# A vision block on one core: third FFN layer in its own buffer, query softmax in place, second norm applied by DVE, list of steps reordered

### Which function is being tuned?

```python
y = relu(batchnorm(conv1_w @ x)); wdyn = conv2_w @ y + conv2_b        # stage A
h = sum_k(patches_k(x) * wdyn_k).reshape(b, h*w, c)                   # stage A
x = layernorm(h)
z = layernorm(x) * ln1_g + ln1_b; xm = z @ Wx + bx                    # stage B
q = softmax(xm @ Wq, axis=-1); k = softmax(xm @ Wk, axis=-2)          # per head, rank 4
fx = (q @ (k.T @ (xm @ Wv))) @ Wo + bo + x
h2 = layernorm(fx) * ln2_g + ln2_b                                    # norm 2
h = h + gelu(h2 @ W1 + b1) @ W2 + b2 + fx                             # stage M
n = layernorm(h); a = relu(n @ Wi.T + bi)                             # norm 3, stage C
for l in range(2): a = relu(a @ Ws[l].T + bs[l] + a @ Wr[l, e].T + br[l, e] + a)   # e = route
out = h + a @ Wo.T + bo
```

### What was edited?

It does six things.

1. `hid_c` becomes a buffer of its own. To make room, `normed` holds half an image and is used for both halves in turn, `qT` holds half, the ring of expert weights has 3 places for 4, `z3T` doubles as the place of some setup constants, and a few small buffers are folded.
2. The logits are stored with all query columns ahead of all key columns, and the normalised query softmax is written over them, with one small buffer `qrow` for maximum, sum and reciprocal.
3. Norm 2 is applied by DVE, two instructions of 128 x 1024 for each half, in place of 16 ACT instructions of 128 x 64.
4. POOL no longer works out the bias of norm 2 (one small instruction for each half), and the mean of norm 2 is now formed with a positive sign.
5. `z 0` of stage B runs in the slot of the same image's stage A, a slot earlier than before, and `norm3` and `norm2` move too.
6. The list of steps is ordered anew.

```diff
-WE_RING = 4
+WE_RING = 3
+X_RING = 4
-ROW_NORMS = (2, 3)
+ROW_NORMS = (3,)
...
-        q = sb("q", [P, HR, HKR])
-        qT = sb("qT", [P, 2 * CHUNKS, P])
+        lg = sb("lg", [P, 2, HR, HKR])
+        qT = sb("qT", [P, CHUNKS, P])
...
-        normed = sb("normed", [P, COLS])
+        normed = sb("normed", [P, HT * W])
+        hid_c = sb("hid_c", [P, HR, 2, CH])
-        hid_c = wide[:, :, :].rearrange("p k n -> p (k n)").rearrange("p (t hh c) -> p t hh c", hh=2, c=CH)
...
             def norm2(im, g):
                 link, s = statistics(2, im, g)
-                pool.tensor_tensor(s[:, 1, :], s[:, 0, :], s[:, 7, :], ALU.mult).then_inc(n2_rows, 1)
...
-            def apply2(im, g):
-                act.wait_ge(n2_rows, 2 * im.i + (g + 1))
-                act.wait_ge(fx_added, 2 * im.i + (g + 1))
-                s, u, v = st[2], tiles(z[:, :]), tiles(z[:, :])
-                for t in range(HT * g, HT * g + HT):
-                    ins = act.activation(u[:, t, :], v[:, t, :], ACT.Identity, scale=s[:, 7, t:t + 1], bias=s[:, 1, t:t + 1])
-                ins.then_inc(n2_ready, 1)
...
             def apply3(im, g):
                 act.wait_ge(n3_rows, 2 * im.i + (g + 1))
-                after(act, lo3, 2 * (im.i - 1) + (g + 1))
+                after(act, lo3, 2 * im.i + g)
...
             def qsum(im):
-                dve.tensor_tensor(q[:, :, :].rearrange("p t (h r) -> p t h r", r=KR), ql,
-                                  qinv[:, :, :].unsqueeze(3).to_broadcast([P, HR, HEADS, KR]),
+                dve.tensor_tensor(ql, ql, qrow[:, :, :].unsqueeze(3).to_broadcast([P, HR, HEADS, KR]),
                                   ALU.mult).then_inc(q_step, 1)
...
+            def apply2(im, g):        # on DVE
+                dve.wait_ge(ln_step[2], 2 * LN_STEPS[2] * im.i + (g + 1) * LN_STEPS[2])
+                dve.wait_ge(fx_added, 2 * im.i + (g + 1))
+                t, s = slice(HT * g, HT * g + HT), st[2]
+                u, v = tiles(z[:, :])[:, t, :], tiles(z[:, :])[:, t, :]
+                mean, scale = (s[:, k, t].unsqueeze(2).to_broadcast([P, HT, W]) for k in (0, 7))
+                dve.tensor_tensor(u, v, mean, ALU.subtract).then_inc(n2_centred, 1)
+                dve.wait_ge(n2_centred, 2 * im.i + (g + 1))
+                dve.tensor_tensor(u, u, scale, ALU.mult).then_inc(n2_ready, 1)
```

The list itself, both versions:

```diff
-  B+ apply2 1, M ft 1, A conv 0, C z3t 2, A conv 1, B+ norm2 0, M w1 0 0, A regroup 0, B+ split2 1, C z3t 3,
-  M w1 0 1, M low 0, M+ norm3 1, A conv 2, B logits 0, A regroup 1, A conv 3, C z3t 0, A prepare 0, M w1 0 2,
-  B zt 1, M w1 0 3, M w2 0 0, A filters 0 0, M w1 1 0, A filters 1 0, M low 1, B logits 1, M w1 1 1, A filters 0 1,
-  A filters 1 1, M w2 0 1, M ft 2, B+ fx 1, A filters 0 2, B scale 1, M w1 1 2, M w2 0 2, A patches 0, B+ norm2 1,
-  M w1 1 3, M low 2, A filters 1 2, M ft 3, B z 0, M w2 0 3, B zt 2, A filters 0 3, M w1 2 0, A filters 1 3,
-  M low 3, B zt 3, M w1 2 1, M stats3 0, B logits 2, M w2 1 0, B logits 3, A regroup 2, M w1 2 2, M w2 1 1, C wi 0,
-  A regroup 3, A patches 1, A patches 2, M w2 1 2, A load, A patches 3, M low 4, B kmax, M w1 2 3, A+ norm0 1,
-  M w1 3 0, A involve 0, B z 1, C wi 1, B qmax, B kshift, M w2 1 3, C e1 0, M low 5, A involve 1, M stats3 1,
-  M w2 2 0, A prepare 1, A regroup 4, M w1 3 1, M w2 2 1, C e1 1, M norm3 0, M w1 3 2, B pool, A patches 4,
-  M w1 3 3, B qsum, C wi 2, B mix, A patches 5, A regroup 5, A norm0 0, M w2 2 2, A patches 6, A regroup 6,
-  A stats0 0, A stats0 1, A prepare 2, B mixt, M w2 2 3, C wi 3, A involve 2, A patches 7, B qt 0, A regroup 7,
-  M low 6, M w2 3 0, M low 7, B experts, M apply3 0, M w2 3 1, B attend 0, M w2 3 2, A involve 3, A prepare 3,
-  B stats2 0, M w2 3 3, C e2 0, B fx 0, B attend 1, C e1 2, B qt 1, B stats2 1, C wi 4, C e2 1, M stats3 2,
-  M stats3 3, C e1 3, C e2 2, C wi 5, M split3 0, B attend 2, C e1 4, C e2 3, B stats2 2, C e1 5, C e2 4, C wi 6,
-  B attend 3, A stats0 2, B- scale 0, C wi 7, C e1 6, C e2 5, C e1 7, C e2 6, B stats2 3, A stats0 3, B- zt 0,
-  C e2 7, B apply2 0, C out 0, C out 1, B split2 0, C out 2, M apply3 1, M- ft 0, M split3 1, C out 3, C- z3t 1
+  C z3t 1, M w1 0 0, B z 1, B+ apply2 1, A conv 0, B zt 1, M w1 0 1, M norm3 0, C z3t 2, A conv 1, M low 0,
+  M w1 0 2, B+ split2 1, A regroup 0, M w1 0 3, A regroup 1, A conv 2, A conv 3, M w1 1 0, C z3t 3, B logits 0,
+  M w2 0 0, A filters 0 0, A filters 1 0, M ft 2, M w1 1 1, M w2 0 1, M low 1, A filters 0 1, C z3t 0,
+  A filters 1 1, A norm0 0, M w1 1 2, B scale 1, B logits 1, M w1 1 3, A filters 0 2, M w2 0 2, M w2 0 3,
+  A filters 1 2, M ft 3, B zt 2, B fx 0, C wi 0, A filters 0 3, M low 2, A regroup 2, A filters 1 3, A regroup 3,
+  B logits 2, M low 3, A prepare 0, M w1 2 0, A patches 0, A regroup 4, B zt 3, A regroup 5, M w1 2 1, A patches 1,
+  M w2 1 0, B norm2 0, M norm3 1, B logits 3, A patches 2, M w2 1 1, M stats3 0, M w1 2 2, A involve 0, C wi 1,
+  B fx 1, A patches 3, M low 4, B kmax, M w1 2 3, M w2 1 2, C e1 0, M w1 3 0, B qmax, B kshift, M w2 1 3, C e1 1,
+  A regroup 6, A involve 1, M w2 2 0, M low 5, A patches 4, M stats3 1, M w1 3 1, M w2 2 1, A prepare 1, B norm2 1,
+  B- z 0, C e2 0, A patches 5, A patches 6, A stats0 0, B pool, M w1 3 2, C wi 2, A stats0 1, M w1 3 3, B qsum,
+  A prepare 2, B mix, A norm0 1, A regroup 7, C wi 3, B mixt, C e2 1, M low 6, M w2 2 2, B qt 0, B experts, C e1 2,
+  M low 7, B attend 0, M apply3 0, C e1 3, C e2 2, B stats2 0, M w2 2 3, A load, B attend 1, A involve 2, M w2 3 0,
+  B qt 1, M w2 3 1, B stats2 1, M w2 3 2, M w2 3 3, C wi 4, A stats0 2, C wi 5, B attend 2, M stats3 2, M stats3 3,
+  B- scale 0, M split3 0, C e1 4, C e2 3, C e2 4, A patches 7, C e1 5, C wi 6, B stats2 2, B attend 3, C wi 7,
+  C e2 5, C e1 6, B stats2 3, C e1 7, A involve 3, C e2 6, B apply2 0, C e2 7, C out 0, A stats0 3, A prepare 3,
+  B split2 0, C out 1, M apply3 1, C out 2, M- ft 0, M split3 1, M- ft 1, B- zt 0, C out 3
```

More of the change, by code:

```diff
@@ L48 @@
 EW = LAYERS * HID + LAYERS
-WE_RING = 4
+WE_RING = 3
+X_RING = 4
 Y_HI_ROWS, Y_LO_ROW, Y_ONE_ROW, Y_ROWS = 96, 64, 96, 99
 B_CONV, B_QK, B_ATT, B_MLP, B_FFN, B_ALL = 0, 96, 160, 224, 288, 352
-SQUEEZE_LOADS, TAP_LOADS, WEIGHT_LOADS, PREP_DVE, PREP_MM = 7, 7, 20, 6, 4
+SQUEEZE_LOADS, TAP_LOADS, WEIGHT_LOADS, PREP_DVE, PREP_MM = 8, 7, 20, 6, 4
 PREP_PARTS = 4
@@ L60 @@
 Q_STEPS, K_STEPS = 5, 5
-ROW_NORMS = (2, 3)
+ROW_NORMS = (3,)
 CONSTANTS = (("ident", P), ("bandmask", W), ("headcols", 2 * P), ("headrows", 4), ("ypick", 6), ("halfpick", 2))
+KEPT = 2
 GROUPS = 6
@@ L154, in sem @@
             return ctx.enter_context(nc.semaphore(name))
-        consts = sb("consts", [P, sum(w for _, w in CONSTANTS)])
+        consts = sb("consts", [P, sum(w for _, w in CONSTANTS[:KEPT])])
+        z3T = sb("z3T", [P, HR, 2, CH], F16)
+        setup = z3T[:, :, :, :].rearrange("p t d c -> p (t d c)").bitcast(F32)[:, 0:sum(w for _, w in CONSTANTS[KEPT:])]
         at = {}
-        for name, w in CONSTANTS:
-            at[name] = consts[:, sum(at[n].shape[1] for n in at):][:, 0:w]
+        for part, names in ((consts[:, :], CONSTANTS[:KEPT]), (setup, CONSTANTS[KEPT:])):
+            a = 0
+            for name, w in names:
+                at[name] = part[:, a:a + w]
+                a += w
         ident, bandmask, headrows = at["ident"], at["bandmask"][0:PK, :], at["headrows"]
@@ L167, in tower_kernel @@
         ones3 = sb("ones3", [P, CW], BF16)
-        neg_half = sb("neg_half", [P, HR])
-        factor = sb("factor", [P, 4, HR])
+        neg_half = sb("neg_half", [P, HT])
+        factor = sb("factor", [P, 4, HT])
         HALF, QUARTER, PER_W, EPSILON = range(4)
@@ L191, in tower_kernel @@
         y16 = sb("y16", [Y_ROWS, COLS], F16)
-        xrun = sb("xrun", [P, 4, WP, PR + 2, PW + 2])
-        xpatch = sb("xpatch", [PK, 4, WP, P])
+        xrun = sb("xrun", [P, X_RING, WP, PR + 2, PW + 2])
+        xpatch = sb("xpatch", [PK, X_RING, WP, P])
         wide = sb("wide", [P, 2, COLS])
@@ L198, in tower_kernel @@
         zT = sb("zT", [P, 2, CW])
-        lg = sb("lg", [P, HR, 2 * HKR])
-        q = sb("q", [P, HR, HKR])
-        qT = sb("qT", [P, 2 * CHUNKS, P])
+        lg = sb("lg", [P, 2, HR, HKR])
+        qT = sb("qT", [P, CHUNKS, P])
         sp2 = sb("sp2", [P, HR, 2 * W], F16)
@@ L208, in tower_kernel @@
         h1 = [sb(f"h1_{p}", [P, COLS]) for p in range(2)]
-        normed = sb("normed", [P, COLS])
-        z3T = sb("z3T", [P, HR, 2, CH], F16)
+        normed = sb("normed", [P, HT * W])
         hid_a = sb("hid_a", [P, 2, 512])
         hid_b = sb("hid_b", [P, 2, 512])
+        hid_c = sb("hid_c", [P, HR, 2, CH])
         ew = sb("ew", [P, WE_RING, EW])
@@ L224, in tower_kernel @@
         ksum = sb("ksum", [P, 4, HKR])
-        qmx = sb("qmx", [P, HR, HEADS])
-        qden = sb("qden", [P, HR, HEADS])
-        qinv = sb("qinv", [P, HR, HEADS])
+        qrow = sb("qrow", [P, HR, HEADS])
         khT = sb("khT", [P, HKR])
@@ L245, in tower_kernel @@
```

(97 more changed lines are left out.)

### What did one profiled run look like?

How to read it: one execution, slowest core, us unless ns; L and a number is a source line. 1 busy time by engine, 2 the same in 40 slices (tenths; PEclk the granted TensorE clock), 3 DMA queues, 4 the chain that set the end, 5 groups by cost and what they waited for, 6 DMA issues and landing times.

```text
span 833.9 us, 17134 instructions
## 1 busy us (share of the span) xinstructions
PE 686.2 (82%) x6201; PEld 473.8 (57%) x6201; DVE 571.3 (69%) x1463; ACT 620.6 (74%) x1168; POOL 415.1 (50%) x666
## 2 busy tenths in 40 slices
PE   2866865984689979998899899997999779967987
PEld 0535742772377567756676567755774656543444
DVE  6856774997599639965897579846995588366121
ACT  1223209775978898989888898889788988899753
POOL 0083359259924982298327841786159713903000
PEclk9989676996799999998999989999999899989999
DMA  6250280004000420041104110412000300120132
GB/s 82 60 107 1 33 121 1 2 7 74 1 1 5 76 58 21 2 78 39 40 2 67 48 42 2 54 38 64 2 3 27 76 2 1 44 59 2 33 88 58
DMA packets 60840, 31.70 MB, mean 38 GB/s; under 512 B 42644, under 2 KB 55636, under 8 KB 60756
## 3 DMA queue, kind: packets, MB, share of 16 engines
q1 hardware_dynamic: 59280, 30.59, 19.2%
q10 hardware_dynamic: 1476, 0.01, 0.2%
HBM read 20.09 MB, written 10.50 MB: 37 GB/s over the span
## 4 chain that ended last, share of the span: by engine, by line
PE 36%; ACT 29%; DVE 22%; issue 8%; POOL 3%; DMA 1%; ACTq 0%; DVEq 0%; POOLq 0%
ACT z L584 9%; ACT normed L600 8%; PE psum L1189 7%; PE psum L1184 5%; PE psum L1041 3%; DVE bn L827 3%; ACT gelu L614 3%; PE psum L1049 2%; PE psum L1133 2%; DVE y L805 2%; DVE xrun L817 2%; PE psum L1083 2%; PE psum L1170 2%; PE psum L1196 2%; DVE kmx L877 2%
## 5 line engine op out<-in xcount | busy, mean ns | idle before, releaser
L486 POOL TENSOR_TENSOR st<-st,neg_half 128x16 f32<-128x16 f32 x48 | 140.0, 2917 | 3.8
L476 POOL TENSOR_TENSOR st<-bn 128x16 f32<-128x16 f32 x48 | 13.6, 284 | 211.6 <-DVE bn L827 211.6
L614 ACT ACTIVATE gelu<-psum,b_col 128x512 f32<-128x512 f32 x128 | 86.7, 682 | 12.1 <-PE psum L1157 11.6
L584 ACT ACTIVATE z<-z,st 128x64 f32<-128x64 f32 x256 | 86.4, 427 | 1.4 <-POOL st L522 1.4
L600 ACT ACTIVATE normed<-h,st 128x64 f32<-128x64 f32 x256 | 86.4, 429 | 0.4 <-POOL st L527 0.4
L933 DVE TENSOR_TENSOR ge_lo<-gelu,ge_hi 128x1024 f16<-128x1024 f32 x64 | 77.7, 1223 | 3.7 <-ACT ge_hi L619 3.6
L513 POOL TENSOR_TENSOR z<-zn,st 128x1024 f32<-128x1024 f32 x16 | 36.4, 2275 | 86.0 <-DVE zn L838 74.8
L1140 PE MATMUL psum<-ident,sp 128*128 128x128 f16 x512 | 45.8, 247 | 39.3 <-DVE sp L913 26.1
L953 DVE TENSOR_TENSOR h<-psum,h 128x512 f32<-128x512 f32 x32 | 22.0, 688 | 73.8 <-PE psum L1196 73.7
L619 ACT ACTIVATE ge_hi<-gelu 128x1024 f16<-128x1024 f32 x64 | 67.7, 1057 | 5.9
L1184 PE MATMUL psum<-hid_a,ew 128*128 128x512 f32 x128 | 69.3, 625 | 1.1 <-ACT wide L632 0.6
(11 more groups left out here) (208 smaller groups left out, 1895.3 us busy)
## 6 DMA issues: line engine op xcount, KB each, us to landing
ew<-expert_w SPq DMA_DIRECT2D x64, 129.0 KB, 2.0
out<-h SPq DMA_DIRECT2D x64, 128.0 KB, 2.4
xpad<-in_x SPq DMA_DIRECT2D x8, 288.0 KB, 5.7
xpad<-in_x SPq DMA_DIRECT2D x8, 272.0 KB, 4.4
xpad<-in_x SPq DMA_DIRECT2D x8, 256.0 KB, 6.6
expert_w<-sp SPq DMA_DIRECT2D x2, 1024.0 KB, 11.5
xpad<-in_x SPq DMA_DIRECT2D x8, 240.0 KB, 7.1
consts<-in_constants SPq DMA_DIRECT2D x1, 230.0 KB
```

What stands on the lines that cost most here:

```text
L486: link(pool.tensor_tensor(s[:, 7, :], s[:, 6, :], neg_half[:, 0:HT], ALU.pow))
L584: ins = act.activation(u[:, t, :], v[:, t, :], ACT.Identity, scale=s[:, 7, t:t + 1], bias=s[:, 1, t:t + 1])
L614: act.activation(gelu[:, u % 2, f, :], psum[:, b, :], ACT.Gelu, bias=b1_col[:, f:f + 1]).then_inc(freed[b], 1)
```

### How fast was the old version?

| what | value |
| --- | --- |
| time, median of 3 (lowest to highest) | 838.05 us (837.96 to 840.86) |
| profiled execution: its time / its span in the trace | 835.67 us / 833.9 us |
| mean granted TensorE clock | 0.927 of full speed |
| PE busy | 686.2 us (82%), 6201 instructions |
| ACT busy | 620.6 us (74%), 1168 instructions |
| DVE busy | 571.3 us (69%), 1463 instructions |
| POOL busy | 415.1 us (50%), 666 instructions |
| chain that ended last, by engine | PE 36%, ACT 29%, DVE 22%, issue 8%, POOL 3% |

### Did it help?

Change in run time: -5.0%.

The kernel after takes 800.21 us (790.84 to 804.48) against 838.26 us, a ratio of 0.950 with a 95% interval of 0.942 to 0.959. Both times are medians of four executions, and the one of 804.48 us counts as a slow one and is left out of the ratio. The profiled execution took 801.76 us with a span of 799.9 us.

A forecast was written before the change was run, and what follows sets the result against it. PE and ACT were taken to bound a full slot together, PE alone after the change. Gains of 16 us (four full slots), about 6 (next slot) and about 5 (drain and filling) sum to 27 us: 811 us, range 795 to 829.

The forecast's parts named there:

- its 27 us: Whole kernel: the forecast's summed gain, from four full slots 16 us, the next slot about 6, drain and filling about 5.
- norm 2 costs ACT about 10.7 us a slot and DVE 4.9 us: Full slot: ACT loses 10.7 us, falling to some 66.5; DVE gains 4.9 us, rising from 65.70 to about 70.6.
- PE recovers half of its idle time, 4 us in each of four full slots, 16 us: Four full slots between 298 and 649 us: PE regains 4 us of idle time in each, its work unchanged.
- A slot can't be shorter than about 79.7 us: Full slot: with ACT relieved, PE's unchanged work becomes the only bound, a floor of about 79.7 us.
- the slot after them gains about 6 us: Slot from 649 to 736.6 us, ACT 77.26 and PE only 71.24 us busy: gains about 6 us.
- drain and filling together about 5 us: Drain with one norm 2 half on its path, filling slots with two images' worth: together about 5 us gained.
- the own buffer takes no work away; it lets the list place the FFN steps more freely: Third FFN layer's own buffer: removes no work, allows freer placing of FFN steps; no size given.
- DVE comes late and the ring of three stalls the FFN, 2 us more a slot, 852 us: Eight slots: DVE's passes delay evictions PE needs, three-place weight ring stalls FFN; 852 us; slower by over 0.5%: chance 0.05.

### Why was the prediction right, and where its steps were not?

The forecast was 811 us in a range of 795 to 829, faster; the kernel took 800.2 us against 838.3. Direction and range hold. How near the sum came is in part luck: its 27 us stand for norm 2 alone, which gave 17.3, and it had nothing for the new list and the shorter ring of expert weights, which moved the time by 33.8 and 14.6 us.

**The main cause.** Two things have to come together: norm 2 leaves ACT, and the list is ordered for that. Norm 2 on DVE alone, in the old list, took 821.0 us, so 17.3 of the 38.1 us. The ring of three expert weights, which pays for the buffer of the third FFN layer, costs 14.6 us by itself under the old list (835.6 us), and 834.0 us is the time of the old list with all the new buffers. On those buffers the new list gives 33.8 us, down to 800.2. But the new list is no gain of its own: with norm 2 kept on ACT the same kernel takes 908.2 us, 70 us over the kernel before. So neither part can be given the 38 us.

**The forecast: norm 2 costs ACT about 10.7 us a slot and DVE 4.9 us.** ACT's part is right: it was 77.2 us busy in a full slot before and 66.2 after. DVE rose by 5.5 us, to 71.3 of 85.4 us, a little more than forecast.

**The forecast: PE recovers half of its idle time, 4 us in each of four full slots, 16 us.** The gain of this stretch is near, but the step is wrong in its mechanism. The forecast's slots ran from seam to seam. Cut where PE starts an image's output matmuls of the FFN, some 4 us ahead of its cuts, the four slots gained 14.6 us: 8.4 are idle time, of 29.0, and 6.2 are busy time, which the forecast held fixed. (Cut at the key maximum of the attention, some 48 us earlier, the four slots gained 10.6 us.) With norm 2 on DVE alone they gained 10.6 us by either cut, and only 2.4 of them are idle time (us, PE busy first, PEclk third from the end; before, after, norm 2 on DVE alone):

```profile
294.00:644.90 350.90, 321.94 (x3065) 228.19 (x3065) 263.08 (x672) 308.93 (x586) 202.57 (x329) 0.97 0.17 35
```

```profile
290.80:627.10 336.30, 315.71 (x3066) 224.75 (x3065) 285.15 (x688) 264.84 (x457) 217.45 (x312) 0.97 0.19 36
```

```profile
298.00:638.30 340.30, 313.70 (x3066) 218.85 (x3065) 288.93 (x689) 269.15 (x456) 219.91 (x321) 1.00 0.18 36
```

In the kernel before, PE waits 1.56 us at each seam for the split of norm 2, and behind it the granted clock falls to 0.50, for 6.8 us at the seam at 388 us, while the FFN's output matmuls run. Norm 2 on DVE takes the wait and the lower clock away there, and other waits, on DVE, make up most of the idle time that this saves. In the kernel after, the clock over the four slots is 0.97 as before, but it falls elsewhere: over the whole span the output matmuls take 60.6 us for 65.2 and the transposes of the split parts 40.2 for 45.8. One of these falls is the change's own: the fetch of an expert's weights queues behind the four loads of the next input, and PE stood for 2.5 us. With the input load issued earlier the full slots came down to 81.1 to 82.3 us and the time to 791.6 us. "A slot can't be shorter than about 79.7 us", PE's busy time in one slot before, does not hold as a floor either: with the load earlier PE was busy for 76.5 us in the shortest slot.

**The forecast: the slot after them gains about 6 us; drain and filling together about 5 us.** By the same cuts the slot after the full ones gained 6.7 us, near enough. Drain and filling gained 12.7 us in place of 5: 9.5 behind the last of these cuts and 3.2 ahead of the first. This term was the most undersized. Norm 2 on DVE alone gave 5.7 us of it in the drain, where three runs of norm instructions had stood on ACT in a row, and lost 4.0 in the filling; the remainder came with the new list.

**The forecast: the own buffer takes no work away; it lets the list place the FFN steps more freely.** This step is the main miss: neither the list nor the ring of three was in the sum. The order of the list on the new buffers is worth 33.8 us, the ring that makes room for the buffer 14.6 us the other way. The new list was not run without the buffer of its own, so what the buffer by itself makes possible is not shown. What each of the moved entries gives is open too: taking over only the FFN's entries made the kernel 905.2 us, so the FFN's new places gain nothing without the rest of the list.

**The rival: DVE comes late and the ring of three stalls the FFN, 2 us more a slot, 852 us.** (Sixteen us on 838 would be 854.) Its mechanism is real: in the old list the ring of three adds 1.8 us to a full slot, with PE waiting 1.7 us for expert weights. It did not set the outcome: under the new list one wait of 2.5 us a slot is left of it, and that one goes with the place of the input load. DVE, the other half of the rival, did not become late enough to matter: it has 14 us to spare in a full slot.

### What carries over to other kernels?

A hand-ordered list of steps and the engine that each step runs on are one decision and are priced together. Here the new list took 34 us off with norm 2 on DVE, and with norm 2 on ACT the kernel that has it took 70 us more than the kernel before. When a buffer is cut to make room for another, look for what that buffer hid: a prefetch ring that gives up one place shows as a wait for a DMA in the slot, and a large load on the same queue between two fetches makes it longer. Look at the slots that lack a stage as well as at the full ones: here they and the drain gave more than half of the gain. Where an engine's idle time seems to be the price of a wait, look at its busy time and clock as well: here norm 2 on DVE alone left PE's idle time in a full slot as it was and shortened its busy time by 2.5 us.

### What did the runs show of the hardware?

An element-wise operation of DVE with both inputs in SBUF waited for one of POOL, and the other way round. With the old list on the new buffers, one first pass of norm 2 took 2.59 us, against a median of 1.22. DVE and then POOL (start us, us, engine, line, what):

```profile
382.28 2.59 DVE L912 TENSOR_TENSOR z<-z,st 128x1024 f32<-128x1024 f32 x1
384.90 1.23 DVE L914 TENSOR_TENSOR z<-z,st 128x1024 f32<-128x1024 f32 x1
```

```profile
381.43 2.36 POOL L522 TENSOR_TENSOR h<-h,z 128x1024 f32<-128x1024 f32 x1 [1.02 <-DVE bn L824]
383.74 1.22 POOL L481 TENSOR_TENSOR st<-bn 128x16 f32<-128x16 f32 x1
384.92 1.30 POOL L482 TENSOR_TENSOR st<-bn 128x16 f32<-128x16 f32 x1
386.18 0.23 POOL L483 TENSOR_TENSOR st<-bn 128x16 f32<-128x16 f32 x1
```

DVE's first pass ends 1.1 us after POOL's large addition, as if it had only run from there, and POOL's small instructions, 0.23 us each otherwise, take 1.22 and 1.30 us while DVE's two passes run. The Trainium skill, page "SBUF — State Buffer", section "Who interferes with whom", states that a DVE instruction with two SBUF inputs contends with a GpSimd instruction that reads SBUF, and that the contention is an exclusive lock on a port pair that the two share. The trace agrees: each time the later instruction ended about its usual length after the earlier one's end, or just behind it. In the kernel after, the 32 passes of norm 2 took 43.2 us, against 39.0 us at their medians of 1.212 and 1.224 us, so moving this work to DVE cost a little more than the sum of its passes; how much of that is this wait was not taken apart.

Fetches of expert weights near the load of the next input also took longer themselves, apart from their place in the queue. In the stretch from 355 to 370 us of the kernel after, the median of three fetches was 3.4 us from issue to landing, over the whole run 2.1 us; the two rows are from the DMA issues of the stretch and of the page.

```profile
ew<-expert_w SPq DMA_DIRECT2D x3, 129.0 KB, 3.4
```

```profile
ew<-expert_w SPq DMA_DIRECT2D x64, 129.0 KB, 2.1
```

The Trainium skill, page "DMA: Bandwidth & Descriptors", section "Issuing engines are not separate DMA queues", states that DMAs started by ScalarE, SyncE or GpSimd run on the same 16 DMA engines and interleave, whichever of them started them. No run here moved the input load to another engine's queue, so whether that would help was not tried.

PE's granted clock fell behind waits. Behind the 1.56 us wait at the seam of the kernel before it was 0.50, from 388.6 to 395.4 us, and 16 output matmuls took 3.51 us, against 1.89 us at the same place with norm 2 on DVE and the clock at 1.00. After the 2.5 us wait of the kernel after, from 368.5 to 371.7 us, the granted clock was 0.60 of full speed, between the levels of 1.2 and 2.4 GHz, and came back to 0.95 in the next 8 us; after a 5.9 us wait in the kernel with the new list and norm 2 on ACT it was 0.50, the lower level, for 11 us. In these places a wait of PE cost more than its own length.
